# Experts on sorted rows: tokens scattered into per-expert rows in memory, 39 tiles of one expert each, results scattered back and summed

### Which function is being tuned?

```python
def _L1_ffn_ref(x, W1, b1, W2, b2, Wg, bg):
    num_experts = W1.shape[0]
    gate_logits = jnp.einsum('bsd,de->bse', x, Wg) + bg
    topk_w, topk_i = jax.lax.top_k(gate_logits, K)
    topk_w = jax.nn.softmax(topk_w, axis=-1)
    w = jnp.sum(jax.nn.one_hot(topk_i, num_experts, dtype=x.dtype) * topk_w[..., None], axis=-2)
    h = jax.nn.gelu(jnp.einsum('bsd,edf->bsef', x, W1) + b1, approximate=False)
    out = jnp.einsum('bsef,efd,bse->bsd', h, W2, w)
    out = out + jnp.einsum('bse,ed->bsd', w, b2)
    return out
...
x = x + _L1_ffn_ref(_layernorm(x), ...)
```

### What was edited?

A token's row (128 normalised features, its row number in the result, and three fields more) goes to memory twice, once for each of its two experts. VectorE works out where: a triangular matmul counts the tokens ahead of it for the same expert, and each expert has a region of 2048 rows in `rows`. GpSimd scatters the rows in 32 indirect transfers of 128 rows. A table, also made on VectorE, names for each of 39 tiles its expert and its first row; the regions were filled before with blank rows, whose results go to rows that nobody reads. Then SyncE loads a tile by its table entry, TensorE turns it, VectorE copies the tile's expert weights (128 x 1024 numbers) from the resident ones into one of three buffers, the tile goes up, through the gelu and down, ScalarE evicts it, and GpSimd scatters it into `halves`. The two halves of every token are read back at the end, multiplied by their weights and added to `acc`, and stored in four pieces.

```diff
 EC = DFF // P
 TILES = NB * NT
+NSLOT = 2
+ROWN = D + 4
+REGION = TILES
+NTL = NSLOT * TILES + NE - 1
+PAD_TILES = NTL - NSLOT * TILES + 1
+NROWS = (NE * REGION + PAD_TILES) * P
+NBUF = 5
 TG = 4
...
+        xg = late[:, 0:NSLOT * TILES * ROWN].rearrange("p (m t c) -> p m t c", m=NSLOT, t=TILES)
...
+        wbuf = [wqkv[:, 2 * DFF * k:2 * DFF * (k + 1)] for k in range(3)]
+        hbuf = [x[:, :, :].rearrange("p c k -> p (c k)")[:, 0:DFF] for x in (gs, hT)]
+        xTe = [xs[:, P * k:P * (k + 1)] for k in range(2)]
+        rowbuf = [t1[:, :, :, :].rearrange("p m h d -> p (m h d)")[:, ROWN * k:ROWN * (k + 1)] for k in range(NBUF)]
+        ybuf = [t2[:, :, :, :].rearrange("p m h d -> p (m h d)")[:, P * k:P * (k + 1)] for k in range(NBUF)]
...
+        rows = nc.dram_tensor("rows", (NROWS, ROWN), F32, kind="Internal").ap()
+        halves = nc.dram_tensor("halves", (NSLOT * TILES * P + NTL * P, D), F32, kind="Internal").ap()
...
+        BLANKS = 4
+
+        def blank_rows(sp, part):
+
+            n = NROWS // P // BLANKS
+            dst = rows.rearrange("(r p) c -> p r c", p=P)[:, part * n:(part + 1) * n, :]
+            sp.dma_start(dst, blank.unsqueeze(1).broadcast_to([P, n, ROWN])).then_inc(ld_blank.sem, 16)
...
+            if last:
+                blank_rows(sp, 0)
             moves(i + 1, 0, 1, 2, 3)
...
+            if last:
+                blank_rows(sp, 1)
+            with sp.Fori(2, NB // 2) as s:
                 moves(i + s, 0, 1, 2, 3)
+            if last:
+                blank_rows(sp, 2)
+            with sp.Fori(NB // 2, NB - 1) as s:
+                moves(i + s, 0, 1, 2, 3)
+            if last:
+                blank_rows(sp, 3)
...
+            pe.wait_ge(ld_late.sem, 16)
+            pe.wait_ge(d_ch.sem, MEMBER)
+            pe.matmul(bank[1][:, 0:P], ident, cst("region"), start=True, stop=False)
+            pe.matmul(bank[1][:, 0:P], cst("later"), member, start=False, stop=True)
+            pe.matmul(bank[1][:, P:2 * P], cst("ones"), member, start=True, stop=True).then_inc(d_count.sem, 1)
...
+        def gate_pool(pool):
+            pool.wait_ge(c_y.sem, c_y.after(NB - 1))
+            pool.wait_ge(ld_late.sem, 16)
+            pool.tensor_copy(xg[:, :, :, D:D + 2],
+                             cst("dest").rearrange("p (m t c) -> p m t c", m=NSLOT, t=TILES)).then_inc(xg_set.sem, 1)
+            wide_rsqrt(pool, 2)
+            for g in range(NGR):
+                pool.wait_ge(w_norm.sem, w_norm.after(2 * NGR + g))
+                t = slice(g * TG, (g + 1) * TG)
+                pool.tensor_copy(xg[:, 1, t, 0:D], xg[:, 0, t, 0:D]).then_inc(xg_set.sem, 1)
+            pool.wait_ge(xg_set.sem, 1 + NGR)
+            pool.wait_ge(ld_blank.sem, 16 * BLANKS)
+            pool.wait_ge(d_ch.sem, PLACED)
+            for t in range(TILES):
+                for m in range(NSLOT):
+                    k = m * TILES + t
+                    pool.indirect_dma_start(rows[:, :], bass.IndirectOffsetOnAxis(ap=slot_u[:, k:k + 1], axis=0),
+                                            xg[:, m, t, :], None).then_inc(xg_sent.sem, 16)
 
         def gate_dve(dve):
             for g in range(NGR):
...
+            for m in range(NSLOT):
+                ins = dve.tensor_tensor(oh[:, m], cst("iota").unsqueeze(1).broadcast_to([P, TILES, NE]),
+                                        by_expert(dixf[:, :, m]), ALU.is_equal)
+            link(ins)
+            link(dve.tensor_tensor(member.rearrange("p (e t) -> p t e", e=NE), oh[:, 0], oh[:, 1], ALU.add))
+            dve.wait_ge(d_count.sem, 1)
+            dve.wait_ge(ld_late.sem, 16)
+            link(dve.tensor_tensor_scan(cum, cst("same"), bank[1][:, P:2 * P], 0.0, ALU.mult, ALU.add))
+            link(dve.tensor_tensor(place, bank[1][:, 0:P], cum, ALU.add))
+            link(dve.tensor_tensor(spot, oh, place.rearrange("p (e t) -> p t e", e=NE).unsqueeze(1).broadcast_to([P, NSLOT, TILES, NE]),
+                                   ALU.mult))
+            link(dve.tensor_reduce(slot, spot, AX.X, ALU.add))
+            link(dve.tensor_copy(slot_u, slot.rearrange("p m t -> p (m t)")))
+
+            link(dve.tensor_tensor(over, cum.rearrange("p (e t) -> p e t", e=NE)[:, :, TILES - 1].unsqueeze(2).broadcast_to([P, NE, TILES]),
+                                   cst("fill").unsqueeze(1).broadcast_to([P, NE, TILES]), ALU.is_gt))
+            link(dve.tensor_reduce(ntile, over, AX.X, ALU.add))
+            link(dve.tensor_tensor_scan(tend, cst("ones")[:, 0:NE], ntile, 0.0, ALU.mult, ALU.add))
+            tile = cst("tile").unsqueeze(2).broadcast_to([P, NTL, NE])
+            link(dve.tensor_tensor(past, tile, tend.unsqueeze(1).broadcast_to([P, NTL, NE]), ALU.is_ge))
+            link(dve.tensor_reduce(tex, past, AX.X, ALU.add))
+            link(dve.tensor_tensor(past, past, ntile.unsqueeze(1).broadcast_to([P, NTL, NE]), ALU.mult))
+            link(dve.tensor_reduce(tst, past, AX.X, ALU.add))
+            link(dve.tensor_tensor(tst, cst("tile"), tst, ALU.subtract))
+            link(dve.scalar_tensor_tensor(out=tst, in0=tex, scalar=float(REGION), in1=tst, op0=ALU.mult, op1=ALU.add))
+            link(dve.tensor_scalar(trow_i, tst, float(P), None, ALU.mult))
+            link(dve.tensor_scalar(tex_i, tex, float(NE - 1), None, ALU.min))
...
+        def turns_of(k, i):
+            return 16 * (i // NBUF + 1) if k is None else 16 * ((NTL - 1 - k) // NBUF + 1)
+
+        def sorted_sp(sp):
+            sp.wait_ge(d_ch.sem, TABLE)
+            sp.wait_ge(xg_sent.sem, 16 * NSLOT * TILES)
+            for i in range(NTL):
+                row = sp.value_load(trow_i[0:1, i:i + 1], min_val=0, max_val=NROWS - P)
+                if i >= NBUF:
+                    sp.wait_ge(e_sent[i % NBUF].sem, turns_of(None, i - NBUF))
+                sp.dma_start(rowbuf[i % NBUF], rows[ds(row, P), :]).then_inc(e_row[i % NBUF].sem, 16)
+            for k in range(NBUF):
+                sp.wait_ge(e_sent[k].sem, turns_of(k, 0))
+            for g in range(NGR):
+                for m in range(NSLOT):
+                    o = (m * TILES + g * TG) * P
+                    sp.dma_start(parts[:, m, g * TG:(g + 1) * TG, :],
+                                 halves[o:o + GW, :].rearrange("(t p) d -> p t d", p=P)).then_inc(f_part[g].sem, 16)
+            for g in range(NGR):
+                sp.wait_ge(f_acc.sem, g + 1)
+                b = g * GW // SEQ
+                sp.dma_start(out[b:b + GW // SEQ].rearrange("b (t p) d -> p (b t) d", p=P),
+                             xtok[:, g * TG:(g + 1) * TG, :]).then_inc(st_out.sem, 16)
+            sp.wait_ge(st_out.sem, 16 * NGR)
+
+        def sorted_pe(pe):
             pe.wait_ge(d_acc.sem, d_acc.after(NGR - 1))
...
+            for i in range(NTL + 2):
+                if i < NTL:
+                    pe.wait_ge(e_row[i % NBUF].sem, turns_of(None, i))
+                    if i >= 2:
+                        pe.wait_ge(e_xT.sem, i - 1)
+                    pe.transpose(bank[i % 2][:, 0:P], rowbuf[i % NBUF][:, 0:D], ident).then_inc(e_turn.sem, 1)
+                if 1 <= i <= NTL:
+                    n = i - 1
+                    pe.wait_ge(e_w.sem, 2 * n + 1)
+                    pe.wait_ge(e_xT.sem, n + 1)
+                    if n >= 2:
+                        pe.wait_ge(e_gelu.sem, n - 1)
+                    for c in range(EC):
+                        mm = pe.matmul(bank[2 + n % 2][:, c * P:(c + 1) * P], wbuf[n % 3][:, c * P:(c + 1) * P], xTe[n % 2],
+                                       start=True, stop=True)
+                    mm.then_inc(e_up.sem, 1)
+                if i >= 2:
+                    n = i - 2
+                    pe.wait_ge(e_gelu.sem, n + 1)
+                    if n >= 2:
+                        pe.wait_ge(e_y.sem, n - 1)
+                    for c in range(EC):
+                        mm = pe.matmul(bank[4 + n % 2][:, 0:P], hbuf[n % 2][:, c * P:(c + 1) * P],
+                                       wbuf[n % 3][:, DFF + c * P:DFF + (c + 1) * P], start=(c == 0), stop=(c == EC - 1))
                     mm.then_inc(e_down.sem, 1)
 
...
+        def sorted_act(act):
             act.preload_act_table(ACT.Gelu)
...
+            for i in range(NTL + 1):
+                if i < NTL:
+                    act.wait_ge(e_up.sem, i + 1)
+                    act.wait_ge(e_w.sem, 2 * i + 2)
+                    if i >= 2:
+                        act.wait_ge(e_down.sem, i - 1)
+                    for c in range(EC):
+                        ins = act.activation(hbuf[i % 2][:, c * P:(c + 1) * P], bank[2 + i % 2][:, c * P:(c + 1) * P], ACT.Gelu,
+                                             bias=b1buf[i % 3][:, c:c + 1])
+                    ins.then_inc(e_gelu.sem, 1)
+                if i:
+                    n = i - 1
+                    act.wait_ge(e_down.sem, n + 1)
+                    if n >= NBUF:
+                        act.wait_ge(e_sent[n % NBUF].sem, turns_of(None, n - NBUF))
```

(166 more changed lines are left out.)

3 lines of the change are left out of this document (2 added, 1 removed).

### What did one profiled run look like?

The page is one execution under the profiler, slowest core; times in us unless marked ns, Lnnn a source line. Parts: engine busy times, 40 slices in busy tenths (PEclk is TensorE's granted clock), DMA queues, the critical chain, the costliest instruction groups (busy, mean ns, idle before and its releaser), DMA issues.

```text
span 2293.0 us, 66456 instructions
## 1 busy us (share of the span) xinstructions
PE 2155.9 (94%) x22442; PEld 1538.2 (67%) x22450; DVE 1497.3 (65%) x3344; ACT 1738.5 (76%) x4328; POOL 1365.8 (60%) x1541
## 2 busy tenths in 40 slices
PE   4799999999999999999999999999999688869999
PEld 2466666666666666666666666666666356649998
DVE  6677777777777777777777777777776366651111
ACT  2588889888898888888988889888888355534444
POOL 2787777877777777777787777877775112100000
PEclk8899999999999999999999999999999699979999
DMA  2222232222322223222232222332222200000000
GB/s 75 58 67 60 49 93 61 61 61 51 89 63 59 65 50 86 66 60 65 50 83 70 59 61 52 81 73 58 59 56 49 74 2 1 0 1 3 5 5 7
DMA packets 156775, 119.49 MB, mean 52 GB/s; under 512 B 45806, under 2 KB 148660, under 8 KB 156596
## 3 DMA queue, kind: packets, MB, share of 16 engines
q1 hardware_dynamic: 156724, 118.82, 21.7%
HBM read 23.28 MB, written 1.05 MB: 11 GB/s over the span
## 4 chain that ended last, share of the span: by engine, by line
PE 72%; ACT 11%; DVE 8%; issue 5%; POOL 1%; another core or an unknown queue 0%; ACTq 0%; POOLq 0%; DVEq 0%
PE bank L554 6%; PE bank L568 6%; PE bank L505 6%; PE bank L460 6%; PE bank L528 5%; PE bank L509 5%; PE bank L1400 5%; PE bank L1391 5%; PE bank L478 5%; PE bank L487 4%; PE bank L587 4%; ACT pr L655 4%; PE bank L518 3%; PE bank L468 3%; PE bank L540 3%
## 5 line engine op out<-in xcount | busy, mean ns | idle before, releaser
L655 ACT ACTIVATE pr<-bank,mx 128x64 f32<-128x64 f32 x1536 | 335.7, 347 | 0.3 <-DVE mx L733 0.2
L712 DVE TENSOR_TENSOR t<-bank,rot_t 128x512 f32<-128x512 f32 x384 | 262.8, 684 | 96.3 <-PE bank L505 91.1
L802 POOL TENSOR_TENSOR qr<-t 128x512 f32<-128x512 f32 x192 | 245.6, 1279 | 122.0 <-DVE t L713 121.9
L790 POOL TENSOR_TENSOR qr<-qr,rn 128x512 f32<-128x512 f32 x192 | 200.7, 1045 | 175.1 <-DVE rn L695 175.1
L713 DVE TENSOR_TENSOR t<-bank,rot_t 128x512 f32<-128x512 f32 x384 | 261.1, 680 | 0.0
L805 POOL TENSOR_TENSOR kr<-t 128x512 f32<-128x512 f32 x192 | 245.6, 1279 | 0.4 <-DVE t L713 0.4
L808 POOL TENSOR_TENSOR sqh<-sq 128x512 f32<-128x512 f32 x192 | 244.6, 1274 | 0.0
L617 ACT ACTIVATE sq<-bank 128x512 f32<-128x512 f32 x192 | 114.3, 595 | 157.9 <-DVE t L713 157.7
L663 ACT ACTIVATE kBD<-bank 64x512 f32<-64x512 f32 x384 | 229.2, 597 | 3.1 <-PE bank L487 0.8
L505 PE MATMUL bank<-wqkv,xs 128*128 128x512 f32 x384 | 208.3, 624 | 12.1 <-ACT sq L617 4.4
L554 PE MATMUL bank<-kBD,qT 128*32 128x128 f32 x6144 | 207.5, 276 | 0.4 <-ACT bank L602 0.3
(11 more groups left out here) (170 smaller groups left out, 4551.8 us busy)
## 6 DMA issues: line engine op xcount, KB each, us to landing
vBD<-vS SPq DMA_DIRECT2D x1152, 64.0 KB, 2.0
vBD<-vS SPq DMA_DIRECT2D x576, 32.0 KB, 1.9
wqkv<-in_L_ffn_Wqkv_dram SPq DMA_DIRECT2D x12, 768.0 KB, 6.6
wo<-in_L_ffn_Wo_dram SPq DMA_DIRECT2D x12, 256.0 KB, 2.7
vBD<-in_L_ffn_W_dram SPq DMA_DIRECT2D x1, 2048.0 KB, 9.5
w<-in_L_ffn_W_dram SPq DMA_DIRECT2D x6, 341.0 KB
const<-in_const_dram SPq DMA_DIRECT2D x1, 1158.0 KB, 5.2
out_dram<-acc SPq DMA_DIRECT2D x8, 128.0 KB, 1.8
```

The costliest lines, as they stand in the source:

```text
L655: ins = act.activation(pr[:, slot % 2, hd, :], bank[5][:, hd * 64:(hd + 1) * 64], ACT.Exp, bias=mx[:, slot % 2, hd:hd + 1])
L712: dve.tensor_tensor(t1[:, m], src, tab[:, 0, :].unsqueeze(1).broadcast_to([P, HH, DH]), ALU.mult)
L790: pool.tensor_tensor(x, x, rn[:, slot, half * HH:(half + 1) * HH].unsqueeze(2).broadcast_to([P, HH, DH]), ALU.mult).then_inc(norm.sem, 1)
L802: pool.tensor_tensor(qr[:, slot].rearrange("p (h d) -> p h d", d=DH), t1[:, 0], t2[:, 0], ALU.add).then_inc(q_add.sem, 1)
```

### How fast was the old version?

| | before |
|---|---|
| time, median of 3 runs | 2301.79 us |
| profiled execution, its own time | 2294.76 us |
| its span in the trace | 2293.0 us |
| granted TensorE clock, mean of the span | 0.975 |
| TensorE busy (PE) | 2155.9 us, 94% |
| weight loads (PEld) | 1538.2 us, 67% |
| VectorE (DVE) busy | 1497.3 us, 65% |
| ScalarE (ACT) busy | 1738.5 us, 76% |
| GpSimd (POOL) busy | 1365.8 us, 60% |
| DMA moved | 119.49 MB |
| granted clock from 2000 to 2050 us | 0.83 |
| granted clock from 2100 to 2250 us | 1.00 |

### What was expected?

A memory loop over five buffers was to bind: starting near 2107 us, 131 us of tiles to 2238, 4 draining, 16 for gather, adds and store to 2258, 8 for fills, a few from span to time: 2272 us, range 2215 to 2345.

### Faster or slower?

Faster: a run takes 3.0% less time than it did.

The changed kernel takes 2229.31 us, the median of 4 runs (2227.8 to 2230.09), beside 2298.61 us of the kernel before (4 runs, 2292.68 to 2301.8): a ratio of 0.9701, 95% interval 0.9676 to 0.9725. The forecast was 2272 us with a range of 2215 to 2345: the time lies in the range, but the gain is 69 us where about 30 was forecast, more than double.

What follows compares the result with a forecast made beforehand.

Steps and rivals of the forecast that it cites:

- 3.2 us a tile: Expert loop: the pace forecast for each tile, with three steps covering some 9 us; 41 steps then take 131 us.
- a loop through memory: Expert tiles: load, transpose, up, gelu, down, evict, scatter, then reuse of one of five buffers was to set the pace.
- some 9 us: Expert loop: forecast length of the chain through memory that three steps must cover, with two pipeline steps inside the loop.
- 41 steps: Expert loop: forecast number of steps for the 39 tiles, 131 us in all.
- the 8 us put down for the blank fills: Last layer: four fills of 2.3 MB each queue ahead of the value moves, 8 us added for stalls.
- the margin: End of the sum: a few us, 6 by the reflection, added from span to time, reaching 2272 us.
- 4 us of draining: After the expert loop's forecast end near 2238 us: draining takes 4 us.
- a scatter for 1.5 us of GpSimd: Scatters: each was taken for 1.5 us of GpSimd and then 2 us to land.
- TensorE no longer binds: Expert stage: 39 transposes and 312 matmuls take TensorE 43 us, 86 at half the clock, so something else sets the pace.
- The loop was to start near 2107 us: Ahead of the experts: indices at 2051.46 us, about 5 us of VectorE links, 32 scatters of 1.5 us.
- Gather, adds and stores: After the loop: a 2 MB gather, like a load of 9.5 us, the adds and the store take some 16 us, reaching 2258.
- The other side: Scatters at 2.5 us of GpSimd: 32 us more ahead, loop near 3.8 us a tile, 25 more; 2329 us, slower (chance 0.32).

### Why the gain was forecast at less than half

**Main cause of the outcome.** The kernel ran all eight experts on all tokens, 64 pairs of a sequence and an expert in 228.5 us, 3.57 us each; the profile showed TensorE busy without a gap from 2061.98 us on. The change runs each token through its two experts alone, 39 tiles at 2.41 us. The stage fell from 228.5 to 102.7 us, by 125.9 us. Sorting ahead of it, above all 32 scatters in a row that took 40.7 us, cost 38.4 us more than the old way to the first expert matmul, adding up the halves behind it 13.3 us, and the start and the gate were 8.2 us later: 65.9 us net in the span, 69 us in the medians. The direction and these three large terms were forecast in their places; the later start and gate were not.

**The step that failed: 3.2 us a tile.** The forecast held that a loop through memory binds (load a tile, turn it, up, gelu, down, evict, scatter, then reuse one of five buffers), that three steps must cover a chain of some 9 us, and so 41 steps would take 131 us. The loop was the right mechanism. Of the row loads, 34 waited for a result scatter to land, 50.8 us in all. With the load waiting for the turn and the index instead, 1.88 us a tile were measured, 2205.88 us in all; with four buffers 3.68 us a tile and 2277.89 us. The chain was mis-sized: three steps of 2.41 us are 7.2 us, and two of 3.68 us 7.4. So the loop ended 31 us earlier than forecast (results complete and gather issued at 2211.29 us instead of 2242), and these 31 us are most of the 43 us between 2272 and 2229. The rest is the 8 us put down for the blank fills and some 4 of the margin. At 2.41 us a tile the forecast's own 41 steps and 4 us of draining give 102.8 us, and 102.65 were measured: its structure held.

**What was too long in the chain.** The forecast took a scatter for 1.5 us of GpSimd, which stood on no row, and then 2 us to land, 3.5 us, and 2.0 us for a load, 5.5 in all. The rows show 0.96 us on GpSimd and a landing 2.3 us after the issue, the 0.96 inside it, and 1.8 us for a row load. In the timeline a result scatter starts at 2117.26 us, the load that waited for it goes out at 2119.65, and the turn of the tile that reuses its buffer starts at 2121.60, 4.3 us for scatter, landing, load and all handing over. The Trainium skill says in Perfetto Trace Analysis, section "DMA Instruction — SWDGE (GPSIMD)", that the profiled span of such an instruction ends when the last core has generated its descriptors, and that transfer may begin before that. The trace agrees that the span does not end with the data: the landing lay 1.3 us behind the end of the 0.96 us span. When the transfer began it does not show. So 2 us to land, counted from the issue, must not be added to the span. These 1.2 us are 0.4 us a tile of the 0.79 between 3.2 and 2.41. Another 0.2 came in when the forecast turned some 9 us over three steps, 3.0 us, into 3.2. The last 0.2 is left for the chain's other steps, which the forecast did not price one by one: 3.5 us by its 9, and 2.9 by the measured 7.2.

**The fills: 8 us that were not there.** The forecast added 8 us because four fills of 2.3 MB queue ahead of the value moves of the last layer. They took 10.8 us to land in the median, but the stretch from the first to the last value matmul of the attention layers took 1682.1 us with them and 1683.2 before. With every fill doubled it was 1682.2, and the time 2230.86 us. The moves, which set values in place for these matmuls, had that much slack.

**TensorE no longer binds: nearly wrong.** The forecast counted 312 matmuls at 122 ns, 43 us. But each f32 matmul is two instructions in the trace, so the rows hold 312 for up and 312 for down: 42.8 and 41.3 us busy, and 12.7 for the turns (the groups overlap, so that TensorE was busy for 82.2 us in all). With the wait for the scatter taken out TensorE was busy for 60.00 of 60 us, at 1.88 us a tile. So TensorE needs 1.88 us a tile, the memory loop 2.41, and only 0.53 us of margin kept the statement true. At the forecast's 3.2 us TensorE would have been idle for some 40% of the loop, an estimate from 1.88 of 3.2; it was busy for 65.88 of 80 us at a granted clock of 1.00.

**Terms that were right, some by balance.** The loop was to start near 2107 us and its first load went out at 2108.64: the scatters took 1.26 us each instead of 1.5 (7.7 us less in 32), and the gate was late by 8.2 us. Of that, 3.8 us had gathered before the gate, and most of them need not belong to the change: the turn of the attention's result began at 2032.89 us in the kernel after, at 2029.95, 2031.55 and 2032.73 in the kernels with the earlier row load, with four buffers and with the fills twice, whose code up to there is the same but for the second fills, and at 2029.13 before. Inside the gate 4.5 us came, 3.1 of them in the matmuls by the gate's weights, 6.84 us instead of 3.78. Their granted clock was 0.50, the lower level of 1.2 GHz, where the kernel before had 0.95 in the same work. There TensorE had been busy without a gap from 2039.40 us on, and the clock rose to 0.99 at about 2043.7; in the kernel after it sat idle for 0.20 us three times in the turns just ahead, waiting for VectorE, and the clock stayed at 0.50 to the end of these matmuls. The three kernels of the experiments took 6.83 to 6.84 us too. Whether the gaps were the reason was not tried. Gather, adds and stores were put at 16 us and took 15.8. Behind that the forecast added 14 us, 8 for the fills and 6 of margin from span to time; the time lay 2.1 us beyond the span.

**The other side.** The strongest way to a slower kernel was 2.5 us of GpSimd for a scatter. It did not happen: 32 in a row went at 1.26 us, 0.96 of work and 0.30 between two, the first alone taking 1.49.

### What carries over to other kernels?

In a loop whose buffers come free only after a trip to memory, that trip can set the pace. Here the chain was some 7.2 us long and was shared by the steps that the buffers left for it: 2.41 us a tile over three steps, 3.68 over two. Count such a chain once, from issue to landing, and do not add a generator's span to a landing that already holds it. Look for what really holds each buffer: the row buffer was free once its tile was turned and its index read, and waiting for the scatter of the result cost 20.3 us of the loop, which one changed wait gave back. Before multiplying a count of matmuls by a mean from the trace, see how many rows of the trace one matmul makes.

### What did the runs show of the hardware?

A scatter of 128 rows ran on GpSimd in 0.96 us, and longer where it started while VectorE was still copying a tile's weights. Timeline of the kernel after, where a copy and a scatter start together; then of the kernel with four buffers, where two scatters start within a copy:

```profile
2078.73 0.73 DVE L1571 COPY wqkv<-vBD 128x1024 f32 x1 [0.34 <-issue]
2078.74 0.96 POOL L1418 DMA_INDIRECT rows<-kBD,ob  x1 [0.30 <-issue]
```

```profile
2124.24 0.69 DVE L1571 COPY wqkv<-vBD 128x1024 f32 x1 [3.16 <-PE bank L1542]
2124.68 1.08 POOL L1601 DMA_INDIRECT halves<-t,ob  x1 [5.76 <-ACT t L1563]
```

```profile
2177.88 0.69 DVE L1571 COPY wqkv<-vBD 128x1024 f32 x1 [1.90 <-PE bank L1542]
2178.11 1.29 POOL L1601 DMA_INDIRECT halves<-t,ob  x1 [2.62 <-ACT t L1563]
```

The Trainium skill, SBUF — State Buffer, section "SBUF: two separate sides", warns that an fp32 copy from SBUF to SBUF on VectorE locks GpSimd out of a shared port, so that it cannot write descriptors. The trace of the kernel with four buffers agrees. With 0.25 us of the copy left the scatter took 0.12 us longer, with 0.46 left 0.33 longer, and with 0.19 left another took 1.03 us: each time the rest of the copy less some 0.12 us. In the kernel after 36 of the loop's 39 scatters started with 0.10 or 0.11 us of a copy left, and all 39 took between 957 and 962 ns; there the copies cost the scatters nothing. Where the two started together the scatter took its 0.96 us, and the copy 0.73 instead of 0.69. A copy that started in the midst of a scatter, once in the kernel with the earlier row load, took 0.88 us instead of 0.69.

A fill of 2.3 MB, 128 partitions to 4352 rows of 528 bytes, landed in 10.8 us in the median beside the value moves of a running attention layer. TensorE stayed busy for 98.91 of 100 us from 1500 us on, a stretch with two fills; it was 98.92 in the kernel before.
